# Gated cross-attention and LUT feed-forward on 8 cores: loads in another order, queries spread by VectorE, scores as two 64-row tiles, early down products, a new order

## The chip, the cores and the metric

The kernel runs on the 8 cores of one Trainium2 chip. Each core takes 2 of the 16 sequences and shares nothing with the others. The metric is the device time of the slowest core in microseconds.

## What is computed

Per sequence: 112 rows `x` of 512 features, 375 context rows, 16 heads of 32.

```
h = layernorm(x)
q, k, v = h Wq^T + bq, ctx Wk^T + bk, ctx Wv^T + bv
p = softmax(clip(q k^T / sqrt(32), -50, 50), masked columns at -50)
d = clip(scale, 0, 0.3) * ((p v) Wo^T + bo)
x = x + tanh(g_xattn) * (layernorm(d) * gamma + beta)
W = lut[idx]          (gate, up: 1376 x 512; down: 512 x 1376; 16 values)
x = x + tanh(g_ffn) * down(silu(gate(layernorm(x))) * up(layernorm(x)))
```

All is float32. The three index matrices come as uint16, and each core makes their weights itself.

## The kernel before

**Expansion.** The weights of the feed-forward are 16,640 columns of 128 partitions, in 11 tiles (gate 512 columns, up 512, down 512; tile 10 is narrower). They are made in 18 chunks (`WIDTH`: 512, fifteen of 1024, 512, 256) from indices in three buffers `idx`, loaded by POOL's queue two chunks at a time. For each chunk ScalarE makes four folds (`fold`, L563) and three masks in PSUM (`mask_out`, L570 and L573), POOL six leaves (`make`, L875), and VectorE five predicated copies (`pick`, L735), which end in `weights`. `picked` counts the picks; `expanded(engine, end)` waits until all chunks up to a column are done.

**Borrowed space.** `wq`, `wk`, `wv` and both contexts lie in the last 9,144 columns of `weights`. POOL doesn't write a chunk over one before its `last_reader`.

**PE's list.** `_plan` gives the order of the units of PE: `hs` (transposes of the normed x), `q`, `k`, `r` (bv as a row), `v`, scores `s{b}{g}{t}` (sequence b, group g of 4 heads, third t of the context), `pv`, `o`, `xn`, and `f{j}`: gate and up of tile j for sequence 0 only, for the first `EARLY` tiles. Unit i writes bank i mod 4 (`BANKS`), and `freed` tells when a bank is empty. After the units come `gate_up(j)` for all 11 tiles (for j < `EARLY` sequence 1 only), each followed by `down(j-1)` for both sequences into banks 2 and 3, and `down(10)`.

**Attention.** A score unit is one product of 128 rows: `k_t` (4 heads x 32) against `q_blk`, in which the four heads' queries stand on the diagonal of a 128x448 block. ScalarE copies q out of PSUM (L587), and eight transfers on SP's queue (L397) place it into `q_blk`, which POOL had set to zero (L979). ScalarE makes exp in place in PSUM (L593), VectorE clips it into `prob` (L671). `pv` uses four tiles of 32 columns each.

**Order.** On ScalarE, VectorE and POOL the expansion is a fixed list with slots between its operations (`paced`): 7 a chunk on ScalarE, 5 on VectorE, 6 on POOL. `ACT_AT`, `DVE_AT` and `POOL_AT` give for each other step the slot from which it runs. Every queue is in order, so a step that waits holds all behind it. SP issues the loads in the order of L378 to L390.

Of the kernel before, what the change touches and what calls it, by code (L numbers as in the profile page):

```python
# [59 lines left out]
EARLY = 7  # L60

ACT_AT = {"tanh": 1, "hs0": 3, "hs1": 4, "q0": 8, "q1": 8, "q2": 14, "q3": 15, "k00": 15, "k01": 15, "k02": 18,
# [6 lines left out]
DVE_AT = {"stats": 1, "r": 15, "v00": 15, "v01": 17, "v02": 20, "clip000": 21, "clip001": 22, "clip002": 22,  # L69
# [8 lines left out]
POOL_AT = {"root": 6, "consts": 8, "affine": 20, "beta0": 23, "beta1": 23, "ln00": 56, "ln01": 56, "ln02": 56,  # L78
    "ln03": 59, "ln04": 59, "ln05": 59, "ln06": 59, "ln10": 66, "ln11": 66, "ln12": 66, "ln13": 67, "ln14": 67,
    "ln15": 67, "ln16": 67}  # L80


def _plan():
    def unit(name):
        UNITS.append((name, len(UNITS) % BANKS))
    for b in range(B):
        unit(f"hs{b}")
    for m in range(KT):
        unit(f"q{m}")
    for m in range(KT):  # L90
        unit(f"k0{m}")
    unit("r")
    for t in range(TT):
        unit(f"v0{t}")

    def scores(b, g):
        for t in range(TT):
            unit(f"s{b}{g}{t}")

    def pv(b, g):  # L100
        unit(f"pv{b}{g}")
    scores(0, 0)
    unit("k10")
    scores(0, 1)
    unit("k11")
    pv(0, 0)
    scores(0, 2)
    unit("k12")
    pv(0, 1)
    scores(0, 3)  # L110
    unit("k13")
    pv(0, 2)
    unit("v10")
    pv(0, 3)
    unit("v11")
    scores(1, 0)
    unit("v12")
    unit("o0")
    scores(1, 1)
    pv(1, 0)  # L120
    scores(1, 2)
    pv(1, 1)
    scores(1, 3)
    pv(1, 2)
    unit("xn0")
    pv(1, 3)
    unit("f0")
    unit("f1")
    unit("f2")
    unit("o1")  # L130
    unit("f3")
    unit("f4")
    unit("f5")
    unit("xn1")
    unit("f6")
# [4 lines left out]
USES = [sum(1 for _, b in UNITS if b == bank) for bank in range(BANKS)]  # L140
# [36 lines left out]
def flamingo_kernel(nc, ins, out):  # L177
# [10 lines left out]
    with top:  # L188
# [8 lines left out]
        bank = [top.enter_context(nc.psum_tensor(f"bank{i}", [P, 512], fp32)) for i in range(BANKS)]  # L197
# [53 lines left out]
        q_blk = sb("q_blk", [P, B, NG, GC])  # L251
# [3 lines left out]
        ones_v = sb("ones_v", [TP, HD])  # L255
        bv_row = sb("bv_row", [TP, H])
# [22 lines left out]
        consts_loaded = sem("consts_loaded")  # L279
        rows_loaded = sem("rows_loaded")  # L280
        idx_loaded = [sem(f"idx_loaded{i}") for i in range(SLOTS)]
        q_placed = sem("q_placed")
        y_stored = sem("y_stored")
        pool_set = sem("pool_set")
        ident_set = sem("ident_set")
        step_done = sem("step_done")
# [28 lines left out]
        CONSTS = 7  # L315
# [53 lines left out]

        def emptied(engine, name):  # L370

            engine.wait_ge(freed[bank_of(name)], use_of(name))

        with nc.Block() as block:

            @block.sync
            def _(sp):
# [10 lines left out]
                for tile, name in ((gamma, "gamma"), (beta, "beta"), (bo, "bo")):  # L388
                    sp.dma_start(tile[:], ins[name]).then_inc(rows_loaded, 16)
# [14 lines left out]
            def _(pe):  # L404
# [110 lines left out]
                def gate_up(j):  # L515
# [5 lines left out]
                    for part, (n_of, read) in enumerate(((gate_mm, silu_done), (up_mm, hid_done))):  # L521
                        if j == 0:
                            pe.wait_ge(freed[part], USES[part])
# [521 lines left out]
```

## Time and profile before

| | us |
|---|---|
| median of 3 runs | 188.88 (188.75 to 190.03) |
| profiled execution | 188.78 |
| its span, slowest core | 185.3 (cores 183.3 to 185.3) |
| PE busy | 151.7 (82%) |
| ScalarE busy | 148.1 (80%) |
| VectorE busy | 141.9 (77%) |
| POOL busy | 141.4 (76%) |

The time of a run is the span and what lies around it. Busy time is the union of an engine's instructions. A float32 product shows as two PE instructions, and the end of each is modelled, so that neighbours overlap in the trace; start to start is the better measure. Each timeline row is one instruction or several alike, with its start, its length, and in brackets how long the engine sat idle before it and for whom it waited.

### The profile page before, as it was taken

The numbers are of one execution on the slowest core, as the hardware profiler recorded it, in microseconds if no ns is written. First come the engines' busy times: TensorE is split into PE (matmuls) and PEld (weight loads), VectorE is DVE, ScalarE is ACT, GpSimd is POOL, SyncE is SP. The second block draws the span as 40 slices with busy tenths as digits, with TensorE's granted clock in tenths as the row PEclk, the third lists the DMA queues.
The fourth block names the chain that finished last, engine by engine and source line by source line (L and its number), as shares of the span: only waits on it lengthen the run. The fifth ranks groups of instructions, "written<-read, shape, count | busy, mean of one in ns | idle before, by whom it ended". The sixth has DMA issues, their size and how long they took to land.

```text
span 185.3 us, 2730 instructions; the slowest of 8 cores (183.3 to 185.3 us)
## 1 busy us (share of the span) xinstructions
PE 151.7 (82%) x952; PEld 98.7 (53%) x952; DVE 141.9 (77%) x195; ACT 148.1 (80%) x188; POOL 141.4 (76%) x158
## 2 busy tenths in 40 slices
PE   0003059999999999999999989998399999999991
PEld 0002059766445446455434548768397657777650
DVE  3180136583599989999998999998859979879953
ACT  3342496999579999999998757993979999999930
POOL 5398368599999948579969736478997799899820
PEclk9999999999999999999999999999879999999998
DMA  4998999208300600023006000004200220010003
GB/s 99 240 168 157 320 315 309 102 0 142 78 0 2 113 0 4 0 41 76 0 0 113 4 0 4 0 2 76 41 0 0 30 55 0 4 16 0 0 0 99
DMA packets 5392, 12.07 MB, mean 65 GB/s; under 512 B 2627, under 2 KB 2883, under 8 KB 4868
## 3 DMA queue, kind: packets, MB, share of 16 engines
q0 software_dynamic: 1440, 4.26, 14.4%
q1 hardware_dynamic: 3940, 7.65, 13.3%
q8 instruction: 7, 0.11, 0.2%
q14 instruction: 5, 0.04, 0.1%
HBM read 15.25 MB, written 0.46 MB: 85 GB/s over the span
## 4 chain that ended last, share of the span: by engine, by line
PE 38%; ACT 23%; DVE 15%; issue 8%; DMA 8%; SPq 3%; POOL 3%; DVEq 0%; POOLq 0%
PE bank L414 23%; ACT ring L563 12%; DMA mask<-in_mask 8%; ACT mask_ps L570 4%; PE bank L466 4%; DVE weights L735 4%; DVE upper L735 4%; ACT mask_ps L573 3%; DVE prob L671 3%; PE bank L482 3%; SPq L383 2%; POOL ring L875 2%; PE bank L496 2%; PE bank L507 2%; PE bank L544 2%
## 5 line engine op out<-in xcount | busy, mean ns | idle before, releaser
L875 POOL TENSOR_SCALAR ring<-ring,slope,height 128x1024 f32<-128x1024 f32 (+2 forms) x72 | 79.4, 1109 | 20.9 <-ACT ring L563 20.6
L563 ACT ACTIVATE ring<-idx,corner 128x1024 f32<-128x1024 uint16 (+2 forms) x72 | 75.3, 1071 | 8.1 <-DMA idx<-in_idx 8.1
L735 DVE COPY_PREDICATED weights<-mask_ps,ring 128x1024 f32<-128x1024 int32 (+2 forms) x36 | 43.3, 1202 | 14.3 <-ACT mask_ps L570 9.7
L735 DVE COPY_PREDICATED upper<-mask_ps,ring 128x1024 f32<-128x1024 int32 (+2 forms) x36 | 43.1, 1197 | 0.0
L414 PE MATMUL bank<-weights 128*128 128x375 f32 (+1 forms) x112 | 42.6, 530 | 0.3 <-ACT weights L583 0.2
L570 ACT ACTIVATE mask_ps<-idx,minus 128x1024 int32<-128x1024 uint16 (+2 forms) x36 | 37.5, 1041 | 2.0 <-DVE weights L735 1.2
L414 PEld LDWEIGHTS bank<-weights 128*128 128x128 f32 (+1 forms) x112 | 20.7, 188 | 19.8 <-issue 12.5
L735 DVE COPY_PREDICATED weights<-mask_ps,upper 128x1024 f32<-128x1024 int32 (+2 forms) x18 | 21.7, 1207 | 11.2 <-ACT mask_ps L573 10.5
L528 PEld LDWEIGHTS bank<-hs_t,weights 128*128 128x128 f32 (+1 forms) x176 | 25.0, 189 | 6.1 <-issue 3.2
L528 PE MATMUL bank<-hs_t,weights 128*128 128x112 f32 (+2 forms) x176 | 26.7, 304 | 0.7 <-DVE weights L735 0.5
L573 ACT ACTIVATE mask_ps<-idx,minus 128x1024 int32<-128x1024 uint16 (+2 forms) x18 | 18.7, 1041 | 5.5 <-DVE upper L735 5.5
L875 POOL TENSOR_SCALAR weights<-idx,pair_step,pair_base 128x1024 f32<-128x1024 uint16 (+2 forms) x18 | 20.0, 1110 | 3.9 <-DMA idx<-in_idx 3.6
L875 POOL TENSOR_SCALAR upper<-idx,pair_step,pair_base 128x1024 f32<-128x1024 uint16 (+2 forms) x18 | 19.9, 1107 | 0.0
L507 PE MATMUL bank<-hs_t,weights 128*128 128x112 f32 x112 | 14.7, 296 | 2.1 <-DVE weights L735 2.1
L414 PE MATMUL bank<-hs_t,weights 128*128 128x224 f32 x32 | 9.0, 460 | 8.6 <-ACT hs_t L603 8.6
L593 ACT ACTIVATE bank<-bank,mask_bias 125x448 f32<-125x448 f32 x24 | 14.1, 618 | 2.5 <-PE bank L466 1.9
L507 PEld LDWEIGHTS bank<-hs_t,weights 128*128 128x128 f32 x112 | 14.4, 211 | 3.0 <-DVE weights L735 2.3
L544 PE MATMUL bank<-weights,q_t 128*112 128x512 f32 (+1 forms) x30 | 14.5, 592 | 0.0
L671 DVE TENSOR_SCALAR prob<-bank 125x448 f32<-125x448 f32 x24 | 13.8, 619 | 0.3 <-ACT bank L593 0.2
L420 PE MATMUL bank<-ident,hs 112*128 112x112 f32 x8 | 1.8, 400 | 14.7 <-POOL hs L919 14.7
L414 PEld LDWEIGHTS bank<-hs_t,weights 128*128 128x128 f32 x32 | 8.2, 261 | 9.4 <-issue 8.9
L466 PE MATMUL bank<-q_blk,weights 128*125 128x448 f32 x24 | 10.0, 551 | 0.4 <-DVE prob L671 0.4
(92 smaller groups left out, 144.1 us busy)
## 6 DMA issues: line engine op xcount, KB each, us to landing
idx<-in_idx POOLq DMA_DIRECT2D x7, 512.0 KB, 5.1
weights<-in_ctx SPq DMA_DIRECT2D x2, 750.0 KB, 14.4
weights<-in_wq SPq DMA_DIRECT2D x1, 1024.0 KB, 10.5
weights<-in_wk SPq DMA_DIRECT2D x1, 1024.0 KB, 16.7
weights<-in_wv SPq DMA_DIRECT2D x1, 1024.0 KB, 15.2
wo<-in_wo SPq DMA_DIRECT2D x1, 1024.0 KB, 16.2
x<-in_x SPq DMA_DIRECT2D x1, 448.0 KB, 4.8
q_blk<-q_t SPq DMA_DIRECT2D x8, 56.0 KB, 3.5
```

The source lines that it names most:

```text
L414: mm = nc.tensor.matmul(to[0:rows, 0:cols], left(k), right(k), start=(k == 0), stop=(k == KT - 1))
L466: nc.tensor.matmul(to[0:TP, 0:GC], k_t[b][:, g, t * TP:(t + 1) * TP], q_blk[:, b, g, :], start=True, stop=True).then_inc(unit_mm, 1)
L507: mm = nc.tensor.matmul(to[:, part * S:(part + 1) * S], weights[:, at:at + P], xf_t[:, k, 0, :], start=(k == 0), stop=(k == KT - 1))
L528: mm = nc.tensor.matmul(bank[part][0:w, first * S:ROWS], weights[:, at:at + w], xf_t[:, k, first:B, :].rearrange("p b s -> p (b s)"), star ...
L544: mm = nc.tensor.matmul(bank[2 + b][0:S, 0:H], left, weights[0:w, at:at + H], start=(j == 0), stop=(j == JT - 1))
L563: nc.scalar.activation(leaf_to(n, leaf), chunk_idx(n), ACT.Abs, bias=corner[:, COLUMN[leaf]:COLUMN[leaf] + 1]).then_inc(fold_done, 1)
L570: nc.scalar.activation(to, chunk_idx(n), ACT.Abs, scale=SPREAD[level], bias=minus[:, level:level + 1]).then_inc(mask_set, 1)
L573: nc.scalar.activation(to, chunk_idx(n), ACT.Relu, bias=minus[:, level:level + 1])\
L593: nc.scalar.activation(from_[0:TP, 0:GC], from_[0:TP, 0:GC], ACT.Exp, scale=SCORE_SCALE, bias=mask_bias[:, t, b:b + 1]).then_inc(exp_done, 1)
L671: nc.vector.tensor_scalar(prob[u % PROB_BUFS][:, t, :], bank[bank_of(name)][0:TP, 0:GC], CLIP_LO, CLIP_HI, ALU.max, ALU.min).then_inc(free ...
L735: nc.vector.copy_predicated(to, choice, other).then_inc(picked, 1)
L875: nc.gpsimd.tensor_scalar(leaf_to(n, leaf), from_, times, plus, ALU.mult, ALU.add).then_inc(leaf_done, 1)
```

## The change

1. The seven small loads ahead of wk are taken from there. bk and bq are issued by ScalarE's queue at the start (`biases_loaded`); bv, mask, the two gates and the scale are issued by SP behind ctx1 (`CONSTS` 7 to 5). tanh moves from slot 1 of ScalarE to 30, POOL's consts from slot 8 to 14.
2. q is not copied by ScalarE. VectorE reads it from PSUM, adds bq, multiplies it by a 0/1 pattern of heads (`head`) and writes it into `q_blk` (`queries`, two operations for each of the four units). The eight transfers, their wait and the memset of `q_blk` go.
3. A score unit is two products of 64 rows each, by `tile_position`, into the two banks of a pair (224 columns each). exp and clip run over both banks. Each score holds a pair out of four banks; `_plan` picks the bank or pair used longest ago, and `begin` waits for the units that were there before (`BEFORE`).
4. `EARLY` is 9 instead of 7: f7 and f8 are new, and `gate_up(7)` and `gate_up(8)` do sequence 1 only. Units d0 to d6 (`DOWNS`) are the down products of sequence 0 for tiles 0 to 6, into bank 2; `down(j)` for these tiles does sequence 1 only.
5. `ORDER` is a new list of units, and the three slot tables are new.

```diff
-EARLY = 7
+DOWN = 2
+EARLY = 9
+DOWNS = 7
+ORDER = (
+    "hs0 hs1 q0 k00 k01 q1 q2 q3 r k02 v00 v01 v02 k03 k10 s000 s001 s002 k11 s010 s011 s012 pv00 pv01 s020 k12 "
+    "s021 s022 s030 s031 s032 k13 pv02 pv03 v10 s100 v11 s101 s102 v12 s110 o0 pv10 s111 s112 s120 s121 pv11 "
+    "s122 s130 s131 xn0 s132 pv12 pv13 f0 f1 f2 o1 d0 f3 f4 f5 f6 d1 f7 d2 d3 d4 d5 d6 xn1 f8").split()
+ACT_AT = {"hs0": 2, "hs1": 2, "k00": 7, "k01": 12, "k02": 16, "k03": 30, "k10": 30, "tanh": 30, "s000": 30,
...
+    "f0": 76, "f1": 79, "f2": 79, "f3": 84, "f4": 85, "f5": 87, "f6": 88, "f7": 92, "xn1": 95, "f8": 97,
+    "silu0": 97, "silu1": 99, "silu2": 101, "silu3": 103, "silu4": 106, "silu5": 110, "silu6": 113, "silu7": 118,
+    "silu8": 122, "silu9": 122, "silu10": 122}
+DVE_AT = {"stats": 1, "q0": 6, "q1": 9, "q2": 10, "q3": 11, "r": 13, "v00": 19, "v01": 19, "v02": 22,
...
+POOL_AT = {"root": 6, "consts": 14, "affine": 34, "beta0": 35, "beta1": 35, "ln00": 61, "ln01": 62, "ln02": 62,
...
+        if name.startswith("s"):
+            place = min(((0, 1), (2, 3)), key=lambda pair: max(age[bank] for bank in pair))
+        else:
+            place = (DOWN if name.startswith("d") else min(free, key=lambda bank: age[bank]),)
...
-                for tile, name in ((gates[:, 0:1], "g_xattn"), (gates[:, 1:2], "g_ffn"), (res[:, 0:1], "res"), (bq[:], "bq"),
-                                   (bk[:], "bk"), (bv[:], "bv"), (mask[:], "mask")):
-                    sp.dma_start(tile, ins[name]).then_inc(consts_loaded, 16)
                 sp.dma_start(wk, ins["wk"]).then_inc(w_loaded["wk"], 16)
                 sp.dma_start(ctx[0], ins["ctx"][0]).then_inc(ctx_loaded[0], 16)
                 sp.dma_start(wv, ins["wv"]).then_inc(w_loaded["wv"], 16)
                 sp.dma_start(ctx[1], ins["ctx"][1]).then_inc(ctx_loaded[1], 16)
+                for tile, name in ((bv[:], "bv"), (mask[:], "mask"), (gates[:, 0:1], "g_xattn"), (gates[:, 1:2], "g_ffn"),
+                                   (res[:, 0:1], "res")):
+                    sp.dma_start(tile, ins[name]).then_inc(consts_loaded, 16)
...
-                emptied(sp, f"q{KT - 1}")
-                sp.wait_ge(pool_set, MASKS + 3)
-                for b in range(B):
-                    for j in range(HG):
-                        rows = slice(j * HD, (j + 1) * HD)
-                        sp.dma_start(q_blk[rows, b, :, j * S:(j + 1) * S], q_t[rows, :, b, :]).then_inc(q_placed, 16)
...
-                        to = begin(name)
-                        nc.tensor.matmul(to[0:TP, 0:GC], k_t[b][:, g, t * TP:(t + 1) * TP], q_blk[:, b, g, :],
-                                         start=True, stop=True).then_inc(unit_mm, 1)
+                        begin(name)
+                        for half in range(2):
+                            rows = slice(half * P // 2, (half + 1) * P // 2)
+                            mm = nc.tensor.matmul(scores_of(name)[:, half, :], k_t[b][rows, g, t * TP:(t + 1) * TP],
+                                                  q_blk[rows, b, g, :], start=True, stop=True,
+                                                  tile_position=(half * P // 2, 0))
+                        mm.then_inc(unit_mm, 1)
...
+                    elif kind == "d":
+                        j, = args
+                        at = TCOL[j] + 2 * KT * JW[j]
+                        expanded(pe, at + H)
+                        emptied(pe, f"f{j}")
+                        if j == 0:
+                            begin(name)
+                        nc.tensor.matmul(bank[DOWN][0:S, 0:H], early_hid[j], weights[:, at:at + H], start=(j == 0),
+                                         stop=False).then_inc(unit_mm, 1)
...
+                    for b in range(B):
+                        made = nc.vector.scalar_tensor_tensor(
+                            q_blk[:, b, m, :].rearrange("p (j s) -> p j s", j=2),
+                            bank[bank_of(f"q{m}")][:, b * S:(b + 1) * S].unsqueeze(1).broadcast_to([P, 2, S]),
+                            bq[:, m:m + 1], head[:].unsqueeze(2).broadcast_to([P, 2, S]), ALU.add, ALU.mult)
+                    made.then_inc(freed[bank_of(f"q{m}")], 1)
```

## Rows read from the trace of the kernel before

**Rows 1.** Busy time by stretch: PE, weight loads, VectorE, ScalarE, POOL, clock, DMA, GB/s.

```profile
0.00:30.00 30.00, 6.70 (x21) 5.86 (x22) 11.23 (x35) 14.65 (x20) 19.62 (x36) 1.00 0.87 223
33.90:157.80 123.90, 117.92 (x824) 73.12 (x823) 108.31 (x133) 111.15 (x136) 101.75 (x100) 0.99 0.17 30
80.00:110.00 30.00, 29.56 (x242) 14.32 (x242) 29.27 (x39) 26.71 (x32) 23.74 (x25) 1.00 0.21 36
130.00:140.00 10.00, 7.42 (x51) 7.21 (x52) 7.08 (x10) 8.66 (x13) 9.57 (x9) 0.83 0.06 12
133.20:181.50 48.30, 47.49 (x236) 35.11 (x236) 39.75 (x49) 42.74 (x58) 40.22 (x41) 0.97 0.06 10
```

**Rows 2.** Timeline of VectorE: last pick of chunks 1, 13 and 17.

```profile
32.60 1.33 DVE L735 COPY_PREDICATED weights<-mask_ps,upper 128x1024 f32<-128x1024 int32 x1 [1.75 <-ACT mask_ps L573]
...
156.45 1.36 DVE L735 COPY_PREDICATED weights<-mask_ps,upper 128x1024 f32<-128x1024 int32 x1
...
177.67 0.45 DVE L735 COPY_PREDICATED weights<-mask_ps,upper 128x256 f32<-128x256 int32 x1
```

**Rows 3.** Timeline of PE: q0 to q3, k12, f0 to f2, f6, then gate, up and down.

```profile
25.06 9.04 PE L414 MATMUL bank<-hs_t,weights 128*128 128x224 f32 x32 [8.59 <-ACT hs_t L603]
...
69.71 2.76 PE L414 MATMUL bank<-weights 128*128 128x375 f32 x8
...
113.34 5.61 PE L507 MATMUL bank<-hs_t,weights 128*128 128x112 f32 x48
...
133.18 3.58 PE L507 MATMUL bank<-hs_t,weights 128*128 128x112 f32 x16 [2.12 <-DVE weights L735]
...
141.89 1.93 PE L528 MATMUL bank<-hs_t,weights 128*128 128x112 f32 x16
143.66 1.02 PE L544 MATMUL bank<-weights,k_t 128*112 128x512 f32 x2
...
159.83 3.22 PE L528 MATMUL bank<-hs_t,weights 128*128 128x224 f32 x16
...
176.22 1.75 PE L528 MATMUL bank<-hs_t,weights 128*96 128x224 f32 x8 [0.45 <-DVE weights L735]
177.81 3.60 PE L544 MATMUL bank<-weights,q_t 128*112 128x512 f32 x8
```

**Rows 4.** Timeline of ScalarE: chunk 1's first fold, tanh, the copy of q1.

```profile
14.16 1.15 ACT L563 ACTIVATE ring<-idx,corner 128x1024 f32<-128x1024 uint16 x1 [2.81 <-DMA idx<-in_idx]
21.16 0.21 ACT L608 ACTIVATE tanh_g<-gates 128x2 f32<-128x2 f32 x1 [5.84 <-DMA mask<-in_mask]
...
31.11 0.45 ACT L587 ACTIVATE q_t<-bank,bq 128x224 f32<-128x224 f32 x1 [1.70 <-PE bank L414]
```

**Rows 5.** Instructions on the weights tile, 0 to 40 us: ns min/median/max of q's products.

```profile
L414 PE MATMUL bank<-hs_t,weights x32: 352/353/714, 25.1 to 33.7; 128*128 128x224 f32 x32
```

**Rows 6.** DMA view, POOL's queue, 0 to 10 and 10 to 20: packets, MB, share.

```profile
q0 software_dynamic: 171, 0.24, 21.3%
...
q0 software_dynamic: 261, 0.94, 63.0%
```

**Rows 7.** Timeline of VectorE: two picks in a row, three clips, a product of 128x224.

```profile
86.32 1.29 DVE L735 COPY_PREDICATED weights<-mask_ps,ring 128x1024 f32<-128x1024 int32 x1
87.52 1.30 DVE L735 COPY_PREDICATED upper<-mask_ps,ring 128x1024 f32<-128x1024 int32 x1
...
105.65 1.67 DVE L671 TENSOR_SCALAR prob<-bank 125x448 f32<-125x448 f32 x3
...
163.47 0.37 DVE L804 TENSOR_TENSOR q_t<-q_t,bank 128x224 f32<-128x224 f32 x1
```

**Rows 8.** Timeline of PE: both halves of pv00, then the three scores of group 2.

```profile
65.78 0.78 PE L482 MATMUL bank<-prob,val 125*32 125x112 f32 x24 [0.38 <-DVE prob L671]
66.38 0.76 PE L482 MATMUL bank<-prob,ones_v 125*32 125x112 f32 x24
67.07 2.52 PE L466 MATMUL bank<-q_blk,k_t 128*125 128x448 f32 x6
```

More of the change, by code:

```diff
@@ L59 @@
 UNITS = []
-EARLY = 7
-ACT_AT = {"tanh": 1, "hs0": 3, "hs1": 4, "q0": 8, "q1": 8, "q2": 14, "q3": 15, "k00": 15, "k01": 15, "k02": 18,
[6 rows of a table removed]
-DVE_AT = {"stats": 1, "r": 15, "v00": 15, "v01": 17, "v02": 20, "clip000": 21, "clip001": 22, "clip002": 22,
[8 rows of a table removed]
-POOL_AT = {"root": 6, "consts": 8, "affine": 20, "beta0": 23, "beta1": 23, "ln00": 56, "ln01": 56, "ln02": 56,
-    "ln03": 59, "ln04": 59, "ln05": 59, "ln06": 59, "ln10": 66, "ln11": 66, "ln12": 66, "ln13": 67, "ln14": 67,
-    "ln15": 67, "ln16": 67}
+BEFORE = {}
@@ L83, in _plan @@
+POOL_AT = {"root": 6, "consts": 14, "affine": 34, "beta0": 35, "beta1": 35, "ln00": 61, "ln01": 62, "ln02": 62,
+    "ln03": 65, "ln04": 65, "ln05": 65, "ln06": 65, "ln10": 77, "ln11": 77, "ln12": 77, "ln13": 82, "ln14": 83,
+    "ln15": 83, "ln16": 83}
 def _plan():
+    last = [None] * BANKS
+    age = [-1] * BANKS
+    free = list(range(BANKS))
     def unit(name):
-        UNITS.append((name, len(UNITS) % BANKS))
-    for b in range(B):
-        unit(f"hs{b}")
-    for m in range(KT):
-        unit(f"q{m}")
@@ L90, in _plan @@
[L90 to L135, printed above, removed]
+        if name == "d0":
+            free.remove(DOWN)
+        if name.startswith("s"):
+            place = min(((0, 1), (2, 3)), key=lambda pair: max(age[bank] for bank in pair))
+        else:
+            place = (DOWN if name.startswith("d") else min(free, key=lambda bank: age[bank]),)
@@ L138 @@
+        names = [n for n, _ in UNITS]
+        BEFORE[name] = sorted({last[bank] for bank in place if last[bank]}, key=names.index)
+        UNITS.append((name, place[0]))
+        for bank in place:
+            last[bank] = name
+            age[bank] = len(UNITS)
+        LAST[:] = last
+    for name in ORDER:
+        unit(name)
 _plan()
 UNIT = {name: i for i, (name, _) in enumerate(UNITS)}
-USES = [sum(1 for _, b in UNITS if b == bank) for bank in range(BANKS)]
 def bank_of(name):
@@ L405, in begin @@
                 def begin(name):
-                    need(pe, freed[bank_of(name)], use_of(name) - 1)
+                    for before in BEFORE[name]:
+                        emptied(pe, before)
                     return bank[bank_of(name)]
@@ L539, in down @@
                         emptied(pe, f"f{EARLY - 1}")
[L540 to L542 removed]
+                        emptied(pe, LAST[DOWN + 1])
+                    for b in range(1 if j < DOWNS else 0, B):
                         left = early_hid[j] if b < first_of(j) else hid[j % 2][0:w, b * S:(b + 1) * S]
@@ L771, in ln, with queries @@
                         nc.vector.bn_stats(stats_b[:, b, 1, :], x1[b][:]).then_inc(ln_dve, 1)
+                def queries(m):
+                    done(dve, f"q{m}")
+                    if m == 0:
+                        dve.wait_ge(biases_loaded, 16 * 2)
+                        dve.wait_ge(head_set, 1 + HG)
+                    for b in range(B):
[4 more added lines that the diff above has]
+                    made.then_inc(freed[bank_of(f"q{m}")], 1)
                 def value_row():
@@ L817, in step @@
                         evacuate(*args)
+                    elif kind == "q":
+                        queries(*args)
                     elif kind == "r":
@@ L964, in _ @@
                 nc.gpsimd.memset(neg_half[:], -0.5).then_inc(x_var, 1)
+                nc.gpsimd.memset(head[:], 0.0).then_inc(head_set, 1)
+                pool.wait_ge(head_set, 1)
+                for j in range(HG):
+                    nc.gpsimd.memset(head[j * HD:(j + 1) * HD, j % 2:j % 2 + 1], 1.0).then_inc(head_set, 1)
+                pool.wait_ge(head_set, 1 + HG)
                 attend = paced(step, POOL_AT)
@@ L978, in _ @@
                         nc.gpsimd.memset(ones_v[:], 1.0).then_inc(pool_set, 1)
-                        nc.gpsimd.memset(q_blk[:], 0.0).then_inc(pool_set, 1)
                     if n > 0 and n % 2 == 0 and n // 2 + SLOTS - 1 < LOADS:
```

38 lines of the change are left out of this document (20 added, 18 removed), and 26 rows, old and new, of tables (ACT_AT, DVE_AT).

## The prediction

> **What bounds the kernel now.** All four compute engines are busy for most of the span, so no total decides, and I went by stages. The stretch table [rows 1] shows: until 30 us nothing is full; from 80 to 110 VectorE is busy for 29.3 of 30 us; from 133 us TensorE (PE) for 47.5 of 48.3. The timelines then give the kernel's two clocks. One is the expansion of indices into weights, 18 chunks of five picks each on VectorE: chunk 1 is done at 33.9, chunk 13 at 157.8, the last at 178.1 us [rows 2]. The other is PE's own list: at 133.18 it starts f6, for which it waited for chunk 10, and from there it works through to 181.4 [rows 3]. Expansion and PE end together, which is why a gain on one alone brings little.
>
> The start has its own chain. ScalarE waits 5.84 us in tanh for the last of the seven small loads that stand ahead of wk, and the copies of hs stand behind that [rows 4]. So PE begins q0 only at 25.06. It is slow there: q1 ends at 31.1, so the first 16 instructions take 6.05 us, and the next 16, to about 33.95, 2.85 [rows 3, 4]. One took 714 ns where 353 is the median [rows 5], which fits its two levels, 1.2 and 2.4 GHz. That start costs 3.2 us.
>
> **The change, part by part.** I work out when chunk 13 is done, then PE's list behind it.
>
> *Start.* With tanh moved to slot 30, ScalarE waits only for the second index load; call its end X, 14.2 before [rows 4]. Now wk follows wq at once and competes with it, where tiny packets stood. POOL's queue, which carries the index loads, moved 0.94 MB from 10 to 20 us, but only 0.24 MB in the first 10, beside x and wq [rows 6]. Bounds for X: 14.2 (no effect), and 18 (the 0.4 MB still missing at 10 us at about 50 GB/s, between those two means, 24 and 94). I take 14.5, since wq itself takes most of the time up to there in both kernels.
> The Trainium skill (DMA: Bandwidth & Descriptors, on arbitration) says that each DMA engine takes its queues in turn, by the packet. That speaks against this part, and the two rows agree in direction. By the rule alone X would be near 18, and the total over 3 us higher.
>
> From X: a fold of 1.1, a mask of 0.6, two copies of hs and PE's turn, together 2.8. Then on PE q0 1.4, k00 and k01 2.55 each, q1 1.4 and 3.2 for the slow start [rows 3]: 11.1. VectorE now spreads the queries and waits for q1 in its slot 9, in chunk 1. So VectorE is full from X + 13.9 = 28.4.
>
> *From there to chunk 13.* Between the ends of chunks 1 and 13 VectorE was busy for 108.3 of 123.9 us, ScalarE for 111.2, POOL for 101.8 [rows 1]. The 15.6 us of VectorE's idle time are what can be gained. VectorE's new share: one pick of chunk 1 more, 1.2 start to start; six hidden products fewer, 0.2 each, and one f product more; six operations that spread q1 to q3. No such operation is in the trace; the nearest, a product from PSUM of 128x224, is 0.37 us long [rows 7]. Bounds 0.3 (less what it overlaps the next) and 0.6; I take 0.35, 2.1. Sum 108.3 + 1.2 - 1.0 + 2.1 = 110.6. ScalarE loses q's copies and some silus and comes to about the same, so moving q to VectorE relieves nothing there. POOL loses a memset and stays below. At 2.4% idle, as from 80 to 110 us [rows 1], 2.65 more. Chunk 13 is done at 28.4 + 110.6 + 2.65 = 141.65, 16.2 before the old 157.8.
>
> *Scores.* One takes 0.82 on PE now, six instructions in 2.5 for three. As two 64-row tiles: between 0.41 (both at once) and 0.82 (in turn). The pv product runs 24 instructions in 0.60, four tiles at once [rows 8], so I take 0.42. The 9.6 us of PE time saved lie where VectorE and ScalarE are the bound, so they count for nothing; with PE as the bound they would be 9.6. But each score now holds two of four banks, so two are in flight, not four.
> The Trainium skill (TensorEngine Tiling (Array Packing), Key Properties) says that changing the tiling mode drains the array. The rows show a small price: pv's second half takes 0.69 up to the next score, its first 0.60, so 0.09 a change. Twenty changes make 1.8 us, in the same covered stretch; the sum would be the same by rule and row.
>
> *Transfers and constants.* The eight q_blk transfers on SP's queue go; they lay under the value products: nothing. POOL's consts step now waits in slot 14 for five loads behind ctx1, and chunk 2's ring leaves, which VectorE needs from about 30 us, are queued behind it. 6.7 MB were moved by 30 us [rows 1], and about 6.3 stand ahead of these loads, so 28 to 31: nothing, or up to 2 us.
>
> *Tail.* f8 needs chunk 13 and is the last unit of PE's list; gate and up of batch 1 for every tile stand behind it. By rows 3: f8 1.85; tile 0 1.77; tiles 1 to 7 each 1.77 and one down product of 0.86, 18.4; tile 8 1.77 + 1.72; tiles 9 and 10 each 3.2 + 1.72; last down 1.72. Sum 37.1. PE will have waited ahead of f8, as it did ahead of f6, whose 16 instructions took 3.58 us where three such units take 5.61, with 0.83 granted in that stretch [rows 1, 3]: 1.7 at most; the early down products run shortly before, so I take half, 0.8. So PE has 37.9 us of work after chunk 13, while the expansion has only the 20.3 from 157.8 to 178.1. PE ends at 179.55. VectorE and the store add 3.9 as before (181.4 to 185.3). Span 183.4. The profiled execution took 188.78 with a span of 185.3, so 3.5 lie outside. **186.9**, against a median of 188.88. Of 16.2 us gained at chunk 13, 14.3 are given back in the tail.
>
> **Rivals.**
> *Smooth.* X stays 14.2, VectorE idles 1.0, PE keeps its clock in the tail and loses half of the slow start: chunk 13 at 138.1, PE end 175.2, total 182.6. For it: the units of batch 1 are spread up to slot 71, where they had crowded VectorE at 100 to 113. Against: PE surely waits before f8, and ScalarE is as full as VectorE.
> *Two banks a score (slower).* The third score of a group waits for the first one's exp 0.52, clip 0.53 and its own product 0.42. If 16 of 24 leave VectorE idle for 0.4 each, 6.4 are added: 193.3. It decides from 2.0 us in all, where the gain is gone. For it: three clips took 1.67 in a row [rows 7] only since three scores were ready. Against: clips lie between picks, which cover most of a round trip.
> *The start brings nothing.* The index load ends at 18, or POOL is held by the constants: 3 more, 189.9.
> *Tiles in turn.* The two row tiles don't overlap: only the round trip grows, about 1.5 us: 188.4.
>
> **How the numbers follow.** The forecast's case (184.9 to 188.9) 0.36; smooth 0.26; two banks 0.22; start or tiles bring nothing 0.16. Within 1% is about what a measurement of this kernel can't tell from no change: 187.0 to 190.8. Faster: smooth 0.26 and half of the forecast's case 0.18, 0.44. Slower: two banks 0.22 and 0.07 of the last case, 0.29. Same: 0.27. The range, 180.5 to 193.5, leaves out the far ends of smooth and of two banks; the likeliest case's own is 184.9 to 188.9.
>
> **What would show it.** Tanh without a wait and the second index load near 14.5; q0 on PE near 17.5; chunk 13 done near 141.5; PE waiting several microseconds for it ahead of f8 and then full for 37 to 39; the last pick 17 us ahead of PE's end; three scores in 1.3 us. Wrong it would be if f8 didn't wait, if VectorE idled for over 5 us between 30 and chunk 13, or if the array stayed slow for much longer than f8.

## The result

The changed kernel is slower: 201.38 us (median of 4 runs, 201.27 to 219.36) against 188.81 for the kernel before in the same batch, a ratio of 1.066 (95% interval 1.060 to 1.072). The forecast was 186.9 and its range ended at 193.5. The profiled execution took 201.37 us, with spans of 193.6 to 199.3. Some executions of a few kernels had some cores at a lower clock and took longer; every ratio leaves them out, and where a median would mix them in, the range of the other runs is given instead.

First the stretch table of the changed kernel, slowest core (columns as in [rows 1]). Its lines are the start, the time from where VectorE is full to the end of chunk 13, two stretches in between, and PE's list at the end.

```profile
0.00:30.00 30.00, 11.22 (x29) 7.36 (x30) 12.74 (x37) 14.13 (x19) 19.98 (x38) 1.00 0.91 229
32.90:158.40 125.50, 104.29 (x770) 63.29 (x769) 114.37 (x134) 109.19 (x128) 97.17 (x98) 0.92 0.15 25
80.00:110.00 30.00, 26.27 (x211) 12.46 (x209) 25.99 (x32) 24.86 (x28) 25.38 (x25) 0.95 0.13 24
110.00:130.00 20.00, 14.19 (x190) 11.21 (x189) 18.80 (x24) 17.42 (x21) 13.19 (x15) 0.66 0.15 27
158.40:195.30 36.90, 36.83 (x222) 28.72 (x222) 21.25 (x34) 21.66 (x38) 19.48 (x23) 1.00 0.02 3
```

From 80 to 110 us VectorE is busy for 26.0 us where it was 29.3 [rows 1]: the change took the bound away from VectorE without giving it to another engine. No engine is full there. From 110 to 130 PE was granted 0.66 of its clock.

VectorE's timeline: where it becomes full, ln13 (line 756), and the last picks of chunks 13 and 17 (before: [rows 2]).

```profile
32.94 0.81 DVE L769 SCALAR_TENSOR_TENSOR q_blk<-bank_pair,bq,head 128x224 f32<-128x224 f32 x2 [4.73 <-PE bank_pair L391]
...
141.60 4.58 DVE L756 SCALAR_TENSOR_TENSOR hs<-delta,rs_b,x 112x512 f32<-112x512 f32 x1
...
157.11 1.30 DVE L724 COPY_PREDICATED weights<-mask_ps,upper 128x1024 f32<-128x1024 int32 x1
...
180.75 0.45 DVE L724 COPY_PREDICATED weights<-mask_ps,upper 128x256 f32<-128x256 int32 x1
```

Chunk 13 is done at 158.4, no sooner than the 157.8 of before. PE's timeline (before: [rows 3, 8]):

```profile
19.68 3.33 PE L391 MATMUL bank_pair<-hs_t,weights 128*128 128x224 f32 x8 [3.14 <-ACT hs_t L590]
23.86 7.53 PE L391 MATMUL bank_pair<-weights 128*128 128x375 f32 x16 [0.86 <-DMA weights<-in_ctx]
31.22 4.70 PE L391 MATMUL bank_pair<-hs_t,weights 128*128 128x224 f32 x24
...
55.63 1.10 PE L445 MATMUL bank_pair<-q_blk,k_t 64*125 64x224 f32 x8 [0.95 <-ACT k_t L574]
...
73.36 1.14 PE L445 MATMUL bank_pair<-q_blk,k_t 64*125 64x224 f32 x8 [0.87 <-DVE prob L660]
76.52 1.11 PE L445 MATMUL bank_pair<-q_blk,k_t 64*125 64x224 f32 x4 [2.02 <-DVE prob L660]
77.56 5.37 PE L391 MATMUL bank_pair<-weights 128*128 128x375 f32 x8
...
158.47 2.04 PE L488 MATMUL bank_pair<-hs_t,weights 128*128 128x112 f32 x16 [2.33 <-DVE weights L724]
160.35 3.74 PE L518 MATMUL bank_pair<-hs_t,weights 128*128 128x112 f32 x32
...
191.83 3.60 PE L533 MATMUL bank_pair<-weights,q_t 128*112 128x512 f32 x8
```

PE waits 2.33 us for chunk 13 and then works through its list until 195.4. Before, the list began with f6 at 133.18 and ended at 181.4 [rows 3]: 48.2 us. Now it begins at 158.5 and takes 36.9. It is 11.3 us shorter and starts 25.3 later, and the difference, 14.0 us, is how much later PE ends. Nine early tiles pay only where chunk 13 is done by 181.4 - 36.9 = 144.5. The rows around 76 us show how VectorE's and ScalarE's work came to stretch: PE waits 2.02 us for a clip, and k13 behind it takes 5.37 us where k12 took 2.76 [rows 3].

POOL may write into wk's space only when k13, its last reader, is done, and waits 6.04 us there:

```profile
83.12 1.19 POOL L879 TENSOR_SCALAR weights<-idx,pair_step,pair_base 128x1024 f32<-128x1024 uint16 x1 [6.04 <-PE bank_pair L391]
```

### The profile page after: what moved, and what is told of

The parts are those of the page before. It is cut to its first block, busy times and chain, and to the rows that moved or that the text cites. A ratio compares the mean times of both kernels' runs of the same rounds, so it can differ in the third digit from the quotient of the medians.

```text
span 199.3 us, 2914 instructions; the slowest of 8 cores (193.6 to 199.3 us)
## 1 busy us (share of the span) xinstructions
PE 155.4 (78%) x1032; PEld 101.8 (51%) x1032; DVE 149.2 (75%) x205; ACT 147.9 (74%) x186; POOL 138.7 (70%) x162
## 4 chain that ended last, share of the span: by engine, by line
PE 42%; ACT 19%; DVE 17%; DMA 11%; issue 9%; SPq 1%; DVEq 0%
PE bank_pair L518 11%; DMA weights<-in_ctx 11%; PE bank_pair L391 9%; ACT ring L552 9%; PE bank_pair L533 6%; DVE weights L724 6%; ACT mask_ps L559 5%; DVE upper L724 4%; PE bank_pair L488 4%; PE bank_pair L477 4%; PE bank_pair L445 3%; PE bank_pair L463 3%; ACT bank_pair L580 3%; DVE prob L660 2%; ACT mask_ps L562 1%
## 5 line engine op out<-in xcount | busy, mean ns | idle before, releaser
L391 PE MATMUL bank_pair<-weights 128*128 128x375 f32 (+1 forms) x112 | 47.6, 581 | 1.6 <-DMA weights<-in_ctx 0.9
L391 PEld LDWEIGHTS bank_pair<-weights 128*128 128x128 f32 (+1 forms) x112 | 22.6, 208 | 23.2 <-issue 16.2
L518 PEld LDWEIGHTS bank_pair<-hs_t,weights 128*128 128x128 f32 (+1 forms) x176 | 22.9, 189 | 4.8 <-issue 3.4
L518 PE MATMUL bank_pair<-hs_t,weights 128*128 128x112 f32 (+2 forms) x176 | 23.7, 288 | 0.0
L488 PE MATMUL bank_pair<-hs_t,weights 128*128 128x112 f32 x144 | 17.0, 277 | 4.7 <-DVE k_t L797 2.3
L488 PEld LDWEIGHTS bank_pair<-hs_t,weights 128*128 128x128 f32 x144 | 16.4, 192 | 6.7 <-DVE weights L724 5.5
L580 ACT ACTIVATE bank_pair<-bank_pair,mask_bias 125x448 f32<-125x448 f32 x24 | 14.2, 604 | 5.1 <-PE bank_pair L445 5.1
L660 DVE TENSOR_SCALAR prob<-bank_pair 125x448 f32<-125x448 f32 x24 | 14.5, 620 | 2.2 <-ACT bank_pair L580 2.1
L445 PE MATMUL bank_pair<-q_blk,weights 64*125 64x224 f32 x48 | 8.7, 455 | 7.4 <-DVE att_t L733 3.3
L533 PE MATMUL bank_pair<-weights,q_t 128*112 128x512 f32 (+1 forms) x26 | 12.8, 593 | 0.0
## 6 DMA issues: line engine op xcount, KB each, us to landing
weights<-in_wk SPq DMA_DIRECT2D x1, 1024.0 KB, 17.1
```

Of the source, the lines that this page charges most:

```text
L391: mm = nc.tensor.matmul(to[0:rows, 0:cols], left(k), right(k), start=(k == 0), stop=(k == KT - 1))
L445: mm = nc.tensor.matmul(scores_of(name)[:, half, :], k_t[b][rows, g, t * TP:(t + 1) * TP], q_blk[rows, b, g, :], start=True, stop=True, ti ...
L488: mm = nc.tensor.matmul(to[:, part * S:(part + 1) * S], weights[:, at:at + P], xf_t[:, k, 0, :], start=(k == 0), stop=(k == KT - 1))
L518: mm = nc.tensor.matmul(bank[part][0:w, first * S:ROWS], weights[:, at:at + w], xf_t[:, k, first:B, :].rearrange("p b s -> p (b s)"), star ...
L533: mm = nc.tensor.matmul(bank[2 + b][0:S, 0:H], left, weights[0:w, at:at + H], start=(j == 0), stop=(j == JT - 1))
L580: nc.scalar.activation(scores_of(name), scores_of(name), ACT.Exp, scale=SCORE_SCALE, bias=mask_bias[:, t, b:b + 1]).then_inc(exp_done, 1)
```

## Experiments

Times are medians unless said otherwise. "Before" was 187.0 to 188.5 us in the batches of these runs and 188.8 in that of the changed kernel, and ratios are against it. So times of two batches can differ by 1 to 2 us for that reason alone.

**1. ln13 one slot later.** ln13 took 4.57 to 4.59 us on six of eight cores, and on those POOL had begun to issue its index load just ahead of it.

```diff
-"ln13": 61,
+"ln13": 62,
```

> The changed kernel with one edit: VectorE's step ln13 runs one pick later (slot 62 instead of 61). Theory stall: on six of eight cores this operation took 4.58 us instead of 0.75, where POOL's index load had been issued 0.18 us before it and three products of POOL followed; on the two cores where it began 0.07 to 0.14 us before that issue it took 0.75. Moved by 1.2 us it should take 0.75 on all cores, chunk 13 comes 3.8 us earlier on them, and the time falls from 201.4 to about 197.6. Rival: the 4.58 us belong to the operation's place behind o1 or to the profile, or the picks absorb them: same time within 1%.

1.066 (1.060 to 1.072), the same. The long ln13 was now on all eight cores: 4.54 on core 2, beside POOL's products, though POOL's issuing of the index load (140.69 to 141.31) was over:

```profile
142.09 4.54 DVE L756 SCALAR_TENSOR_TENSOR hs<-delta,rs_b,x 112x512 f32<-112x512 f32 x1
```

So the issuing wasn't the cause. The transfer behind it could still be under way (a load takes 5.9 us to land here), but experiment 11, which leaves the load where it is, rules that out. What was left was POOL's products themselves.

**2. Every score product twice.** Is it the clock, lost in the short waits, that costs the time?

```diff
+                        for again in range(2):
```

> The changed kernel, but every score product is made twice in a row into the same banks (result unchanged). It adds 24 times about 0.4 us of PE work where PE has waits. Theory round trip: the time from a free pair of banks to exp grows by 0.4 us a score, so 3 to 8 us more in all, 204 to 209. Theory clock: PE waits so often between 75 and 127 us that it runs at half clock there (0.66 granted from 110 to 130); more work in the waits keeps it at full clock, k13 takes 2.8 instead of 5.4, and the time stays at 201 or falls to 198. Both can hold and cancel; the granted clock from 110 to 130 us and k13's length tell them apart.

1.069 (1.063 to 1.076), within the interval of the changed kernel. The clock came back (0.974 to 0.991 by core, where it was 0.938 to 0.948), and the time stayed. That the added products and their longer round trip took what the faster clock gave fits this, but the two weren't measured apart. The slowest cores can be compared, since ln13 took 4.58 us on both: spans of 198.5 here and 199.3 there. Stretches of its slowest core:

```profile
60.00:80.00 20.00, 16.51 (x186) 11.39 (x185) 16.75 (x21) 17.83 (x24) 13.48 (x13) 1.00 0.08 10
80.00:110.00 30.00, 27.14 (x238) 14.43 (x236) 27.45 (x33) 25.96 (x28) 26.26 (x25) 0.99 0.16 30
```

At the full clock VectorE still idles for 3.25 us of the first 20 and 2.55 of the next 30. A slow clock may make the waits longer, but it isn't what makes them.

**3. The scores alone, in the kernel before.** Two row tiles in a pair of banks, the order and slots of before.

```diff
-                        nc.tensor.matmul(to[0:TP, 0:GC], k_t[b][:, g, ...], q_blk[:, b, g, :], ...)
+                        for half in range(2):
+                            nc.tensor.matmul(scores_of(name)[:, half, :], k_t[b][rows, g, ...], q_blk[rows, b, g, :],
+                                             tile_position=(half * P // 2, 0), ...)
```

> The kernel before with one part of the change: scores as two 64-row tiles into a pair of banks (banks given out by the new rule), with the order, the slots, the loads and the placing of q of before. Theory two banks: only two scores in flight, so VectorE and ScalarE wait in the score groups; 3 to 8 us more than before, 192 to 197. Rival: the pair costs nothing, PE's 9.6 us saved show as earlier values and projections because PE is full from 34 to 100 us in this order; 184 to 188. Three scores should take about 1.3 us on PE instead of 2.5.

212.52 us, 1.132 (1.126 to 1.138): this part alone costs 24 us. PE's granted clock fell too, to 0.92 to 0.94 by core from 0.98 to 0.99. The largest waits from 60 to 135 us that concern scores, in total, times, longest:

```profile
ACT bank_pair L573 <- PE bank_pair L444: 13.6, 13, 3.1
DVE prob L651 <- ACT bank_pair L573: 8.5, 7, 3.7
PE bank_pair L444 <- DVE prob L651: 7.2, 6, 2.5
```

It is a ring: PE waits for the clip, ScalarE for PE's product, VectorE for the exp. The product itself is faster (a score, four instructions, is 0.65 us long in the trace), but the third score of a group can't start before the first has left its banks.

**4. A pair of banks held, the product unchanged.** Is it the tiles or the banks? The score is again one product of 128 rows by 448 columns into one bank, while its pair stays reserved.

```diff
-                        for half in range(2): ... (two products, two banks)
+                        mm = nc.tensor.matmul(scores_of(name), k_t[b][:, g, t * TP:(t + 1) * TP], q_blk[:, b, g, :], ...)
```

> The kernel before, its score product unchanged (128 rows, 448 columns, one bank), but each score holds a pair of banks while it is in flight, as in the kernel with two-tile scores alone (212.5 us). If the number of banks is the cause: 210 to 215, with the same waits of ScalarE and VectorE for PE. If the two row tiles themselves are (their switches, or the clock that they get): 188 to 192.

1.111 (1.099 to 1.122), with runs of 208.03 and 211.10 us. The banks alone bring some 20 of the 24 us; what makes the last few was not looked into. Its waits over the same stretch:

```profile
ACT bank_pair L570 <- PE bank_pair L442: 13.8, 13, 1.8
DVE prob L648 <- ACT bank_pair L570: 9.1, 9, 1.8
PE bank_pair L442 <- DVE prob L648: 5.9, 8, 2.1
```

The same ring, from two scores in flight instead of four. In the whole of the kernel before, ScalarE waited for PE's scores 1.9 us:

```profile
ACT bank L593 <- PE bank L466: 1.9, 2, 1.6
```

The Trainium skill (TensorEngine Tiling (Array Packing), Gotcha 1: PSUM Pressure) says that different row tiles write to different banks and can't use one at the same time. No run here put both tiles in one bank; what the runs show is the price of the second bank.

**5. The start alone, in the kernel before.** The loads' order, tanh in slot 30, POOL's consts in slot 14.

```diff
-                for tile, name in (... "g_xattn" ... "g_ffn" ... "res" ... "bq" ... "bk" ... "bv" ... "mask"):  (ahead of wk)
+                for tile, name in (... "bv" ... "mask" ... "g_xattn" ... "g_ffn" ... "res"):  (behind ctx1)
+                act.dma_start(bk[:], ins["bk"]) ... act.dma_start(bq[:], ins["bq"])
```

> The kernel before with one part of the change: bk and bq on ScalarE's queue, the other five small loads behind ctx1, tanh in slot 30, consts in slot 14, affine in 34; ScalarE still copies q, everything else as before. Theory: PE begins q0 near 20 instead of 25 us, and as PE is full up to 100 us in this order, the values come 4 to 5 us earlier; 184 to 187. Rival: the gain is lost again by chunk 13, since VectorE and ScalarE are full from 60 us on: 187 to 190.

183.36 to 184.13 us, 0.977 (0.973 to 0.982). Chunk 1 is done at 28.8 where it was 33.9, chunk 13 at 153.8 where it was 157.8: most of the gain at the start arrives.

**6. Start and query spread.** The same and the change's second part, with the queries in four blocks for the one-bank score, everything else as before.

```diff
-"q0": 8, "q1": 8, "q2": 14, "q3": 15,   (ScalarE)
+"q0": 6, "q1": 7, "q2": 9, "q3": 10,    (VectorE)
```

> The kernel before with the change's first two parts: the start as in the run with the start alone (183.8 us) and the queries spread by VectorE into four blocks in place of ScalarE's copies and SP's eight transfers; before's order, early tiles and one-bank scores. VectorE gets eight operations of about 0.4 us. If VectorE is full behind its start that is 1.5 to 3 us: 184.5 to 187. Rival: ScalarE, relieved of four copies, lets the folds come sooner and it pays: 181 to 183.5.

182.45 to 182.80 us, 0.968 (0.964 to 0.972). Against 183.4, the middle run of experiment 5, the spread brings 1 us at most, and does no harm. Two numbers of this kernel serve below: its chunk 13 is done at 153.0, and between 33 and 153 us VectorE idles for 11.9, although this kernel is faster than before.

**7. The changed kernel with one-bank scores.** Its third part undone, the order kept.

```diff
-            place = min(((0, 1), (2, 3)), key=lambda pair: max(age[bank] for bank in pair))
+            place = (DOWN if name.startswith("d") else min(free, key=lambda bank: age[bank]),)
```

> The changed kernel with its third part undone: a score is again one product of 128 rows by 448 columns into one bank, so four scores can be in flight; order, slots, start, query spread (now 448 wide, four blocks) and early down products stay as changed. Two-banks theory: the 8.5 us that VectorE idles beyond the forecast between 33 and 158 us mostly go, chunk 13 is done near 150, the time falls from 201.4 to 191 to 195, while the 4.5 us of ln13 stay. Rival (the new order is at fault, the scores only ride along): over 199.

200.12 us, from a single run, so there is no ratio; its spans are 190.5 to 198.0. Chunk 13 was done at 151.2 to 155.5 on six cores of another execution, where it was 152.8 to 158.4. Busy time from 33 us to chunk 13, core 2:

```profile
33.00:151.10 118.10, 102.89 (x714) 60.23 (x712) 110.47 (x132) 106.54 (x127) 96.82 (x98) 0.97 0.16 27
```

On this core VectorE idles for 7.6 us, against 11.0 on the same core with two banks. But it is the best one: on the six cores together the mean is 9.4, against 10.6. ln13 took 1.63 us on these cores, 3 less than where it was held up in the changed kernel, and this explains most of the 2.8 us by which chunk 13 came sooner on them. So one bank a score saves some 1 us in this order, and experiments 12 and 13, where ln13 is never held up, agree: 196.4 to 196.6 us with two banks, 195.05 to 197.20 with one. And where PE has its list starting at 151.2 there is still nothing to spare: something in the order costs that has nothing to do with scores.

**8. The scores in the old order.** Start, spread and two-tile scores with before's order, slots and seven early tiles.

```diff
-EARLY = 9
-DOWNS = 7
+EARLY = 7
+DOWNS = 0
... (ORDER and the slot tables of before, with VectorE's queries as in 6)
```

> The changed start, queries spread by VectorE and two-tile scores in a pair of banks, but in before's order, with before's slots, seven early tiles and no early down products. It differs from the run with start and spread alone (182.5 us) only in the scores, and from the changed kernel (201.4) only in order and tail. If the round trip of a score that holds two banks costs in this order what it cost beside the old start (212.5 against 188.8): 202 to 208. If the queries' transfers or the old start had a share in that loss: 188 to 196.

207.87 us, 1.109 (1.100 to 1.118). Against experiment 6 two-bank scores cost 25 us in this order. In the new order they cost some 1 us (7). The new order mends what the scores break, and brings a loss of its own.

**9. The late tail alone.** Experiment 6 with nine early tiles, seven early down products, and silus and hidden products in the changed kernel's slots.

```diff
-EARLY = 7
-DOWNS = 0
+EARLY = 9
+DOWNS = 7
... (f7, f8 and d0 to d6 in ORDER; slots of silus and hidden products)
```

> The run with start and spread alone (182.5 us), scores in one bank, with only the changed kernel's tail: nine early tiles, seven early down products, silus and hidden products in the changed kernel's slots. PE's list behind f8 hangs on chunk 13 instead of chunk 10. If that is what costs: chunk 13 done near 149 to 151, PE 37 us more, 3.9 and 3.5 around: 192 to 196. If the tail is harmless and the order before it costs: 181 to 185.

199.53 us, 1.063 (1.055 to 1.070): 17 us lost on 182.5, by the tail alone, and with one-bank scores. The theory was right and its size too small. PE of its slowest core:

```profile
138.38 3.76 PE L465 MATMUL bank_pair<-hs_t,weights 128*128 128x112 f32 x16 [2.77 <-DVE weights L701]
141.93 5.13 PE L475 MATMUL bank_pair<-weights,k_t 128*112 128x512 f32 x10
146.90 0.55 PE L377 MATMUL bank_pair<-ident,delta 112*128 112x112 f32 x4
153.22 3.76 PE L465 MATMUL bank_pair<-hs_t,weights 128*128 128x112 f32 x16 [5.77 <-DVE weights L701]
156.77 2.92 PE L495 MATMUL bank_pair<-hs_t,weights 128*128 128x112 f32 x24
...
189.07 3.60 PE L510 MATMUL bank_pair<-weights,q_t 128*112 128x512 f32 x8
```

PE has nothing to do but wait for chunks 11 and 13, and its list starts at 153.2. In experiment 6 it starts behind chunk 10, with all the waiting ahead of it:

```profile
127.35 3.76 PE L479 MATMUL bank_pair<-hs_t,weights 128*128 128x112 f32 x16 [2.10 <-DVE weights L716]
130.90 5.03 PE L509 MATMUL bank_pair<-hs_t,weights 128*128 128x112 f32 x32
```

Chunk 13 is done at 153.0 in 6 and at 153.2 in 9. Tile 0 of the last list starts at 156.8, not 130.9. Those 26 us, in which PE could have worked through early tiles' second halves while VectorE still expanded, are given up for a list 10 us shorter (130.9 to 176.8 there, 156.8 to 192.7 here).

**10. Eight early tiles.** The changed kernel without f8.

```diff
-EARLY = 9
+EARLY = 8
... (f8 out of ORDER and the slot tables; xn1 from slot 95 to 93)
```

> The changed kernel with f8 taken out (eight early tiles, not nine), which was the one unit at PE's end that needs chunk 13. By the forecast's account PE's list behind it starts when xn1 is ready, near 156.3 rather than 158.5, and has 1.3 us more for tile 8: 201.4 falls to 198 to 200. Rival: PE's tail hangs on the later silus and chunks: 201 to 203.

204.2 us, from a single run, so there is no ratio, but no gain was seen. On core 1 of the profiled run PE was through with xn1 at 146.9 and with tile 0 by 149.8, but began tile 1 only at 151.95, behind silu0, which ScalarE made at 151.56 in slot 97; and hid0 followed on VectorE at 153.01, still in slot 72, in chunk 14. Taking one unit away isn't enough where the slots behind it stay.

**11. POOL waits for ln13.** ln13 reads two operands from SBUF, delta and x, while POOL runs product upon product. Here POOL's next series starts only when ln13 is done.

```diff
+                    if n == 12:
+                        pool.wait_ge(ln_dve, LN + 4)
```

> The changed kernel, with one wait more: POOL, behind its index load after chunk 12, waits until VectorE's ln13 (two inputs from SBUF, 4.58 us where 0.75 is normal) has run, before it starts its next products. If ln13 is held off by POOL's unbroken series: ln13 takes 0.75 on all cores, chunk 13 is done 3 us sooner on six of the eight, 201.4 falls to 197.5 to 199. If something else holds ln13: 4.5 us stay and the time is 201 to 204.

196.60 to 197.43 us, 1.050 (1.042 to 1.059). That is 4 us less than the changed kernel by the times, and 3 by the ratios, as the kernel before was faster in this batch too. POOL's rows of core 5 in the changed kernel (its ln13 stands above, 141.60 to 146.18), then VectorE's and POOL's of core 3 here:

```profile
141.42 0.62 POOL L867 DMA_DIRECT2D idx<-in_idx  x1
142.09 1.19 POOL L879 TENSOR_SCALAR weights<-idx,pair_step,pair_base 128x1024 f32<-128x1024 uint16 x1
143.28 1.18 POOL L879 TENSOR_SCALAR upper<-idx,pair_step,pair_base 128x1024 f32<-128x1024 uint16 x1
144.46 1.19 POOL L879 TENSOR_SCALAR ring<-ring,slope,height 128x1024 f32<-128x1024 f32 x1
```

```profile
141.20 0.74 DVE L756 SCALAR_TENSOR_TENSOR hs<-delta,rs_b,x 112x512 f32<-112x512 f32 x1
...
141.02 0.62 POOL L867 DMA_DIRECT2D idx<-in_idx  x1
142.06 1.19 POOL L879 TENSOR_SCALAR weights<-idx,pair_step,pair_base 128x1024 f32<-128x1024 uint16 x1 [0.42 <-DVE hs L756]
```

In both, ln13 begins 0.18 us behind the start of the index load. In the changed kernel POOL's product starts 0.49 us into it, and ln13 ends half a microsecond behind the third product; here POOL waits 0.42 and ln13 takes 0.74. It took 0.74 or 0.75 on all eight cores, and on the slowest chunk 13 was done at 154.5, not 158.4.

**12. Seven early tiles in the changed kernel**, on top of 11; silus, hidden products and xn1 earlier.

```diff
-EARLY = 9
+EARLY = 7
... (f7 and f8 out of ORDER; slots of xn1, silus and hidden products)
```

> The changed kernel with POOL's wait for ln13 (197.2 us) and with seven early tiles, not nine, all seven with early down products; f7 and f8 are left out, and xn1, silus and hidden products move earlier. If what remains of the loss is PE's list hanging on chunk 13: PE starts it near 150 instead of 154.5, with 2.7 us more in it: 193 to 196. If the order ahead of it holds PE, ScalarE or VectorE back as much: 196 to 199.

196.41 and 196.61 us, 1.047 (1.036 to 1.058): hardly a gain on experiment 11. PE starts its list at 152.2, right behind xn1 (150.95): now the order ahead of xn1 holds it.

**13. The order alone**: 12 with one-bank scores.

> The same, with one-bank scores: start, spread and the changed order of units are left of the change; two-bank scores, two more early tiles and the hold-up of ln13 are gone. It differs from the run with start and spread alone (182.5 us) in order, slots and seven early down products. If scores, tail and hold-up explain the loss: 182 to 187. If the order itself costs: 189 to 194.

195.05 to 197.20 us, 1.044 (1.033 to 1.054). Of the whole change only start, spread, order and early down products are left, and it is still 13 us above experiment 6. PE around the second attention output (line 457) and xn1:

```profile
130.35 3.69 PE L457 MATMUL bank_pair<-wo,att_t 128*112 128x512 f32 x8
...
149.23 0.55 PE L380 MATMUL bank_pair<-ident,delta 112*128 112x112 f32 x4
150.61 3.80 PE L498 MATMUL bank_pair<-hs_t,weights 128*128 128x112 f32 x32 [0.84 <-ACT hs_t L570]
```

and in experiment 6:

```profile
114.09 3.69 PE L468 MATMUL bank_pair<-wo,att_t 128*112 128x512 f32 x8
...
124.64 0.60 PE L391 MATMUL bank_pair<-ident,delta 112*128 112x112 f32 x4 [1.52 <-POOL delta L900]
```

The new tables have the clips of batch 1's last group in VectorE's slots 51 to 53, not 44, the layer norm behind them in slots 60 to 63, not 51, and POOL's last steps of it in slots 82 and 83, not 67. The second output comes 16 us later and xn1 25. In return chunk 8 is done at 100.2, not 108.4, and nothing on PE needs it then. Which of these slots makes how much of the 25 us wasn't tried.

**14. wk held back.** Experiment 6, with wk's load issued only when the second index load has landed.

```diff
+                sp.wait_ge(idx_loaded[1], 16)
                 sp.dma_start(wk, ins["wk"]).then_inc(w_loaded["wk"], 16)
```

> The run with start and spread alone (182.5 us), with wk's load issued only once the second index load has landed. If wk's traffic is what made that load 2.4 us later than forecast (it landed near 16.9, and near 14.2 in the kernel before): it lands at 14 to 14.8, ScalarE's fold begins there, chunk 0 is done 2 to 2.5 us sooner, and the time falls by 0 to 2 us, to 180.5 to 182.5. If wq and x alone make it late: it lands at 16.5 or later still and the held loads cost time: 183 to 186.

181.61 us, 0.968 (0.960 to 0.975), all runs between 181.21 and 181.76. Chunk 1's first fold on ScalarE in 6, then here:

```profile
16.69 1.15 ACT L544 ACTIVATE ring<-idx,corner 128x1024 f32<-128x1024 uint16 x1 [4.75 <-DMA idx<-in_idx]
```

```profile
14.63 1.15 ACT L545 ACTIVATE ring<-idx,corner 128x1024 f32<-128x1024 uint16 x1 [2.57 <-DMA idx<-in_idx]
```

So it is wk's traffic that makes the index load late. Chunk 0 comes 2.1 us sooner (17.1, not 19.2). The mean span of the cores fell from 179.5 to 178.1 and the time by 1 us; the ratio is that of 6 within its interval, so a gain is likely but not clear of noise. No kernel here had a lower time.

**15. hid0 later.** Experiment 6, where VectorE waited 3.4 us for PE's first gate and up products.

```diff
-"hid0": 57, "f6": 57, "hid1": 59,
+"hid0": 59, "f6": 59, "hid1": 60,
```

> The run with start and spread alone (182.5 us), with hid0 and f6 two picks later (slot 59, hid1 60), because VectorE waited 3.4 us at slot 57 for PE's first gate and up products. The picks run in that gap: the last pick comes 1 to 2.5 us sooner, 180.5 to 181.8. Rival: ScalarE is the next bound in that stretch (VectorE waits about 1 us for it in every chunk) and nothing is gained: 182 to 183.

182.78 us, 0.975 (0.968 to 0.982): the rival was right. The last pick came at 172.8, not 173.5, and PE ended 0.7 us sooner on the slowest core; the time shows nothing of it.

## Why the prediction was wrong

By its own steps, in the profiled execution, slowest core:

| step | forecast | measured | difference |
|---|---|---|---|
| VectorE full from | 28.4 | 32.9 | +4.5 |
| VectorE's work to chunk 13 | 110.6 | 110.5 (114.37 less 3.83 of ln13's hold-up) | -0.1 |
| VectorE idle | 2.65 | 11.1 (125.5 less 114.37) | +8.5 |
| ln13 held off | 0 | 3.8 (4.58 less 0.75) | +3.8 |
| PE's work after chunk 13 | 37.9 | 37.0 | -0.9 |
| from there to the span's end | 3.9 | 3.9 | 0.0 |
| around the span | 3.5 | 2.1 | -1.4 |

Together 14.4 of the 14.5 us between 186.9 and 201.37.

**Right.** The frame held: chunk 13 sets PE's list, PE waits ahead of f8 and is then full, and the last pick (181.2) lies 14 us ahead of PE's end, where 17 was forecast. VectorE's work was summed to 0.1 us. A spread operation took 0.40 where 0.35 was taken. The constants' loads landed at 30.5, within the 28 to 31 given, while VectorE was still waiting for PE. And the tail was sized to within 1 us; f8 took 2.04, so PE kept its clock better than the half step that I allowed.

**The two row tiles, half right.** Two scores take 1.10 us (55.63), some 0.57 each from start to start: between 0.42, which was taken for tiles side by side, and 0.82 in turn. So they overlap in part, and three scores take 1.7 us, not 1.3. This changed little, as the scores' PE time wasn't the bound.

**Start, mis-sized by 4.5.** X was put at 14.5, between 14.2 and 18; it was 16.9, and experiment 14 shows that wk's traffic does it:

```profile
16.91 1.15 ACT L552 ACTIVATE ring<-idx,corner 128x1024 f32<-128x1024 uint16 x1 [5.53 <-DMA idx<-in_idx]
```

The Trainium skill (DMA: Bandwidth & Descriptors, Queues, rings and completion order, on arbitration) had this direction, with each DMA engine taking its queues in turn; by that rule X would have been near 18, and the measured value lies nearer to it than to mine. The other 2.1 lie in PE: q0 took 3.33 for eight instructions, k00 waited 0.86 for ctx0, and k00 and k01 took 7.53 where 5.1 was taken. I had read the slow first products as the halved clock. The granted clock reads 1.00 up to 30 us in both kernels, so the rows don't show that, and the cause stays open.

**VectorE's idle time, the step that failed most.** I carried the 2.4% of the stretch from 80 to 110 over to everything from 30 us to chunk 13. That was never near: the kernel before idled for 15.6 us in its own stretch [rows 1], experiment 6 for 11.9, and no core of any run here came below 7.6. The changed kernel idled for 11.1, over the 5 that I had named as a sign of being wrong. The largest of VectorE's waits from 35 to 158.4 us, in total, times, longest:

```profile
DVE weights L724 <- ACT mask_ps L559: 2.2, 4, 1.3
DVE prob L660 <- ACT bank_pair L580: 2.1, 5, 0.8
DVE inv_den L731 <- PE bank_pair L463: 1.6, 1, 1.6
```

The rival "two banks a score" named a mechanism that exists, and I gave it 0.22 on the ground that clips lie between picks, which cover a round trip. Experiments 3, 4 and 8 show that ground to be wrong in the old order, where two banks cost over 20 us. But it isn't what made the 8.5 here: in the new order, which spreads the scores, only 2.1 us are waits of a clip for its exp, and with one bank a score most of the idle time stays (7, 13). It is made of many waits of 1.6 us and less, for masks, for attention outputs, for the layer norm. PE at half its clock after its own waits and POOL's 6.04 us behind k13 are there too, and I priced neither; how much of the 8.5 each makes wasn't measured.

**ln13, not foreseen.** I took 0 for it. It took 0.74 to 0.78 in every kernel but the changed one and experiments 1, 2, 7 and 10, the ones with the new order and without the wait of experiment 11. With that wait it was back at 0.75, and 3 to 4 us came back.

**What the forecast didn't ask.** It put chunk 13 at 141.65 and hung the nine-tile tail on that. The break-even, 144.5, could have been worked out beforehand; it leaves 2.9 us, less than the error of the start alone, and beyond it each microsecond is lost in full. In no run here had the slowest core chunk 13 before 151.5 (experiment 14). Experiments 9, 12 and 13 show two separate ways to the same loss: PE's list hangs on chunk 13 (9), or on xn1, which the new order makes 25 us later (13). Undoing one leaves the other, which is why 7, 10 and 12 brought so little each. How the loss divides between the two in the changed kernel itself stays open.

## What to carry over

Before moving work ahead of a late dependency, work out from the trace when that dependency must be met for the move to break even, and compare that with when it is met now. Take idle time from the whole stretch that you forecast, not from its fullest part. A faster product that holds twice the buffers can lose far more than it gains, where producer, exp and clip go round in a ring; count what is in flight, not only what one takes. And a large load put in place of small ones delays whatever small load on another queue is wanted first; a wait ahead of it is cheap.

## Of the hardware, not expected

- A VectorE operation with two operands in SBUF (112x512) took 4.58 us in place of 0.75 beside POOL's unbroken products, and ended half a microsecond after the last of them. A product that began 0.49 us into it was enough; where the next product began 0.81 us after its start (core 4: 139.72 and 140.53), it was already done, in 0.75. The Trainium skill (SBUF — State Buffer, SBUF: two separate sides) says that whichever of such an operation and a GpSimd operation that reads SBUF starts first has their shared port for the whole instruction, and the other waits. The trace agrees that they exclude each other. It differs in two points: here the VectorE operation had started first and still lost, and it waited out three POOL instructions in a row (142.09 to 145.65), not one. In experiment 7 it waited for one only, and took 1.63; what decides between the two stays open.
- Waits of 2 to 3 us on PE, with short products between, were followed by a granted clock of 0.66 from 110 to 130 us, and k13 (77.56), with 0.51 granted from 76 to 82, took twice its time. Every score product made twice brought the clock back and no time.
